# Early routing of the first two steps, held-back loads, a burst of eight gathers and six result buffers in a routed feed-forward kernel

### What does this kernel compute?

```python
def attn(dec, enc, w, b):                 # w: 2*512
    return (dec @ w[512:])[:, :, None] + (enc @ w[:512])[:, None, :] + b
def ffn(x, gate_w, expert_w):             # 8 experts, 512 x 512 each
    chosen = argmax(einsum('bsh,eh->bse', x, gate_w), -1)
    return x + einsum('bsef,bse->bsf', einsum('bsh,efh->bsef', x, expert_w), one_hot(chosen))
x = x + attn(layernorm(x), ctx, w, b)     # x, ctx: 32 x 512 x 512 float32
x = x + ffn(layernorm(x), gate_w, expert_w)
```

### What was edited?

The first two steps have their scores computed two parts a slot and are routed at slots 8, 8 and 9 of the step, not 10, 11 and 12. The weight work starts at slot 16, not 12. From the fifth half on, loads of ctx and x are issued on ScalarE's queue not before slot 18, one half a slot; the fourth halves are issued on SyncE's queue ahead of and behind the first weight transfer. Queue writes go four and four in two slots, not three, three and two. The first eight gathers stand together in the first gather slot. The result has six buffers, not four. Some work changes its order within a slot.

```diff
--- before.py
+++ after.py
@@ -36,11 +36,14 @@
 
 W_TOP = 13
 LN_SHIFT = 8
-IN_BUFS, X_BUFS, RES_BUFS = 3, 16, 4
+IN_BUFS, X_BUFS, RES_BUFS = 3, 16, 6
 W_HALF = HC * H
 W_BATCH_E = E // 2
 
 SCORE, ROUTED, RANKED, ENQUEUED, ROWS_AT = 6, 10, 11, 12, 16
+EARLY = {ROUTED: 8, RANKED: 8, ENQUEUED: 9}
+EARLY_STEPS = 2
+WEIGHTS_AT, HOLD = 16, 18
 GATHER, SQUARE, MIX, NORM, MULTIPLY, FINISH, SCATTER = 25, 28, 33, 34, 36, 37, 38
 STEPS = NG + 5
 
@@ -307,15 +310,31 @@
 
         def weights_at(u, offset):
 
-            return [e for e in range(E) if 12 + e + offset == u]
+            return [e for e in range(E) if WEIGHTS_AT + e + offset == u]
 
         def weights_batch_at(u, offset):
-            return [b for b in range(2) if 12 + W_BATCH_E * (b + 1) + offset == u]
+            return [b for b in range(2) if WEIGHTS_AT + W_BATCH_E * (b + 1) + offset == u]
 
         def step_at(u, offset):
 
             s, left = divmod(u - offset, TS)
             return s if left == 0 and 0 <= s < NS else None
+
+        def routing_at(u, stage):
+
+            s, early = step_at(u, stage), step_at(u, EARLY[stage])
+            if early is not None and early < EARLY_STEPS:
+                return early
+            return s if s is not None and s >= EARLY_STEPS else None
+
+        def scored_at(s, c):
+
+            return s * TS + SCORE + (c // 2 if s < EARLY_STEPS else c)
+
+        def loads_at(u, used):
+
+            return [m for m in range(IN_BUFS + 1, 2 * NS)
+                    if u == max(used((m - IN_BUFS) // 2, (m - IN_BUFS) % 2) + 1, HOLD + m - IN_BUFS - 1)]
 
         def rows_before(u):
 
@@ -334,24 +353,35 @@
             for k in range(2):
                 sp.dma_start(gates[:, k, :, :], heads).then_inc(heads_in, 16)
             sp.dma_start(bias[:, :], mlp_bias.partition_broadcast(P)).then_inc(bias_in, 16)
-            for s in range(2):
-                for m in (0, 1, 2)[2 * s:2 * s + 2]:
-                    sp.dma_start(c_in[:, m, :, :], ctxT[m // 2, m % 2]).then_inc(c_loaded[m], 16)
-                for m in (0, 1, 2)[2 * s:2 * s + 2]:
-                    sp.dma_start(x_in[:, m, :, :], xT[m // 2, m % 2]).then_inc(x_loaded[m], 16)
-                if s == 0:
-                    sp.dma_start(payload[:, :, :], pay).then_inc(pay_in, 16)
-                    sp.dma_start(no_rows[:, :], blank).then_inc(blank_in, 16)
+            sp.dma_start(no_rows[:, :], blank).then_inc(blank_in, 16)
+            def load_ctx(m):
+                sp.dma_start(c_in[:, m % IN_BUFS, :, :], ctxT[m // 2, m % 2]).then_inc(c_loaded[m % IN_BUFS], 16)
+
+            def load_x(m):
+                sp.dma_start(x_in[:, m % IN_BUFS, :, :], xT[m // 2, m % 2]).then_inc(x_loaded[m % IN_BUFS], 16)
+
+            load_ctx(0)
+            load_ctx(1)
+            load_x(0)
+            load_x(1)
+            sp.dma_start(payload[:, :, :], pay).then_inc(pay_in, 16)
+            load_ctx(2)
+            load_x(2)
 
             def alone(semaphore, value):
                 sp.wait_ge(semaphore, value)
                 sp.sem_inc(sp_waited, 1)
 
-            for e in range(E):
-                sp.dma_start(w_stage[e], w_T[e]).then_inc(w_in[e], 16)
+            alone(c_scored, 2)
+            load_ctx(3)
+            sp.dma_start(w_stage[0], w_T[0]).then_inc(w_in[0], 16)
+            alone(x_scored, 2)
+            load_x(3)
             alone(blank_in, 16)
             for j in range(TS):
                 sp.dma_start(queue[DUMMY + j * P:DUMMY + (j + 1) * P, :], no_rows[:, :]).then_inc(dummy_set, 16)
+            for e in range(1, E):
+                sp.dma_start(w_stage[e], w_T[e]).then_inc(w_in[e], 16)
 
             def end_queues():
                 alone(ends_set, 1)
@@ -410,15 +440,16 @@
                                         bounds_check=tokens_max, oob_is_err=False)\
                     .then_inc(stored[n % RES_BUFS], 16)
 
-            enqueues = ((0, 1, 2), (3, 4, 5), (6, 7))
-
             def slot(u):
-                for k, tiles in enumerate(enqueues):
-                    s = step_at(u, ENQUEUED + k)
+                for k in range(2):
+                    s = routing_at(u - k, ENQUEUED)
                     if s is not None:
-                        for j in tiles:
+                        for j in range(4 * k, 4 * k + 4):
                             enqueue(s, j)
-                if mix_on(u - GATHER):
+                if u == GATHER:
+                    for n in range(TS):
+                        gather(n)
+                if u >= GATHER + TS and mix_on(u - GATHER):
                     gather(u - GATHER)
                 if tile_on(u - SCATTER):
                     scatter(u - SCATTER)
@@ -521,17 +552,14 @@
                     split_high(e)
                 for e in weights_at(u, 1):
                     weights_sum(e)
-                for h in range(2):
-                    s = step_at(u, 2 * h + 2)
-                    if s is not None and 2 * s + h + IN_BUFS < 2 * NS:
-                        load_ctx(2 * s + h + IN_BUFS)
-                    s = step_at(u, SCORE + 2 * h + 2)
-                    if s is not None and 2 * s + h + IN_BUFS < 2 * NS:
-                        load_x(2 * s + h + IN_BUFS)
+                for m in loads_at(u, lambda s, h: s * TS + 2 * h + 1):
+                    load_ctx(m)
+                for m in loads_at(u, lambda s, h: scored_at(s, 2 * h + 1)):
+                    load_x(m)
                 s = step_at(u, 3)
                 if s is not None:
                     copy_enc_scores(s)
-                s = step_at(u, SCORE + 3)
+                s = routing_at(u + 1, ROUTED)
                 if s is not None:
                     copy_scores(s)
 
@@ -693,22 +721,25 @@
                     transpose_ln(n + 1)
                 if mix_on(u - MIX):
                     spread_enc(u - MIX)
-                s = step_at(u, RANKED)
+                s = routing_at(u, ROUTED)
+                if s is not None:
+                    transpose_scores(s)
+                s = routing_at(u, RANKED)
                 if s is not None:
                     rank_tokens(s)
-                s = step_at(u, ROUTED)
+                s = step_at(u, ROWS_AT)
                 if s is not None:
-                    transpose_scores(s)
+                    enc_to_rows(s)
                 k = half_at(u, SQUARE + 2)
                 if k is not None:
                     transpose_onehot(k)
                 s = step_at(u, 4)
                 if s is not None:
                     transpose_enc(s)
-                for c in range(HC):
-                    s = step_at(u, SCORE + c)
-                    if s is not None:
-                        score(s, c)
+                for s in range(max(0, (u - SCORE) // TS - 1), min(NS, u // TS + 1)):
+                    for c in range(HC):
+                        if scored_at(s, c) == u:
+                            score(s, c)
                 for c in range(HC):
                     s = step_at(u, c)
                     if s is not None:
@@ -716,9 +747,6 @@
                 s = step_at(u, SCORE)
                 if s is not None:
                     score_enc(s)
-                s = step_at(u, ROWS_AT)
-                if s is not None:
-                    enc_to_rows(s)
                 for b in weights_batch_at(u, 1):
                     transpose_sums(b)
                 for b in weights_batch_at(u, 2):
@@ -925,9 +953,9 @@
             def spread(ap):
                 return ap.unsqueeze(1).to_broadcast([P, TS, E])
 
-            def pick_full(g, all_routed):
+            def pick_full(g):
                 routed(min(g + 1, NS - 1), "counts")
-                tt(full_i[:, :], counts[:, :], table("ceil_add" if all_routed else "floor_add"), ALU.add)\
+                tt(full_i[:, :], counts[:, :], table("ceil_add" if g + 1 >= NS - 1 else "floor_add"), ALU.add)\
                     .then_inc(pick, 1)
                 picked(g, "full_i")
                 ts(full[:, :], full_i[:, :], 7, None, ALU.logical_shift_right).then_inc(pick, 1)
@@ -1035,25 +1063,27 @@
                     ALU.mult, ALU.add).then_inc(res_set, 1)
 
             def small(u):
-                g = (u - ENQUEUED - TS) // TS
-                picks = ENQUEUED + TS * (g + 1)
-                if 0 <= g < NG:
-                    if u == picks:
-                        pick_full(g, g + 1 >= NS - 1)
-                    if u == picks + 1:
-                        pick_experts(g)
-                    if u == picks + 2:
-                        pick_entries(g)
-                    if u == picks + 3:
-                        pick_done(g)
-                    if u == picks + 4:
-                        pick_scales(g)
+                s = routing_at(u, ROUTED)
+                if s is not None:
+                    choose(s)
+                s = routing_at(u, RANKED)
+                if s is not None:
+                    find_entries(s)
```

(13 more changed lines are left out.)

### Where does the old version spend its time?

One profiled execution on the slowest core, in us unless ns is written; L12 is line 12 of the kernel. 1 busy time (PEld: TensorE's weight loads), 2 busy tenths in 40 slices (PEclk: granted clock), 3 DMA queues, 4 the chain that ended last, 5 costly groups with the idle time before them and its releaser, 6 DMA issues.

```text
span 686.0 us, 14443 instructions
## 1 busy us (share of the span) xinstructions
PE 568.5 (83%) x3809; PEld 290.7 (42%) x3870; DVE 471.4 (69%) x1438; ACT 341.6 (50%) x671; POOL 420.8 (61%) x404
## 2 busy tenths in 40 slices
PE   4422444999899989898999999999989989999994
PEld 2111112554444445354445454444444545555552
DVE  4126964877586868586768686868678967787662
ACT  1046634555364645454545555555545655676650
POOL 4042575767567676667566677676747777567432
PEclk9975556999999999999999999999999999999998
DMA  8999367695958686676768585967533555343110
GB/s 310 418 393 359 123 232 239 172 316 163 328 160 272 223 262 228 211 259 219 275 185 310 178 310 162 323 178 259 164 131 102 155 125 186 115 153 111 73 78 12
DMA packets 59114, 145.29 MB, mean 212 GB/s; under 512 B 32796, under 2 KB 33180, under 8 KB 49824
## 3 DMA queue, kind: packets, MB, share of 16 engines
q0 software_dynamic: 25776, 67.54, 30.0%
q10 hardware_dynamic: 8352, 60.82, 26.0%
q1 hardware_dynamic: 24912, 16.01, 7.5%
HBM read 112.42 MB, written 35.83 MB: 216 GB/s over the span
## 4 chain that ended last, share of the span: by engine, by line
POOL 27%; DMA 24%; issue 19%; PE 17%; DVE 7%; SPq 3%; ACT 0%; POOLq 0%; DVEq 0%; ACTq 0%
POOL queue L392 13%; PE ps_mm L682 13%; DMA out<-res,meta 9%; POOL xb L402 7%; DMA meta<-queue 7%; POOL out L408 6%; DMA w_all<-in_w_T 6%; DVE w_all L797 2%; PE ps_lnT L661 2%; DMA queue<-payload,entry 2%; SPq L351 1%; DMA xb<-in_x,meta 1%; DVE res L1034 1%; PE ps_bcast L653 1%; DVE xb L1020 1%
## 5 line engine op out<-in xcount | busy, mean ns | idle before, releaser
L682 PE MATMUL ps_mm<-w_all,hiT 128*128 x1080 | 325.7, 383 | 1.1
L505 ACT ACTIVATE hiT<-ps_lnT 128x512 f16<-128x512 f32 x135 | 80.6, 597 | 255.9 <-PE ps_lnT L661 255.9
L682 PE MATMUL ps_mm<-w_all,loT 128*128 x540 | 206.2, 382 | 0.0
L392 POOL DMA_INDIRECT queue<-payload,entry x128 | 130.8, 1022 | 118.9 <-DVE payload L914 84.7
L1034 DVE SCALAR_TENSOR_TENSOR res<-ps_mm,pick_scale,xb 128x512 f32<-128x512 f32 x135 | 101.2, 750 | 133.6 <-PE ps_mm L682 80.2
L402 POOL DMA_INDIRECT xb<-in_x,meta x136 | 145.6, 1071 | 73.0 <-issue 38.9
L408 POOL DMA_INDIRECT out<-res,meta x135 | 137.3, 1017 | 65.0 <-issue 35.9
L682 PEld LDWEIGHTS ps_mm<-w_all,hiT 128*128 128x128 f16 x1080 | 100.8, 98 | 123.5 <-issue 23.8
L497 ACT ACTIVATE ln<-xb,ln_bias,rstd 128x512 f32<-128x512 f32 x135 | 108.4, 803 | 0.0
L475 ACT ACTIVATE junk<-xb,meta 128x512 bf16<-128x512 f32 x136 | 97.0, 713 | 18.7 <-DMA xb<-in_x,meta 18.7
L1020 DVE SCALAR_TENSOR_TENSOR xb<-xb,delta,ps_bcast 128x512 f32<-128x512 f32 x136 | 100.4, 738 | 2.2 <-PE ps_bcast L653 1.7
(11 more groups left out here) (113 smaller groups left out, 428.3 us busy)
## 6 DMA issues: line engine op xcount, KB each, us to landing
c_in<-in_ctxT ACTq DMA_DIRECT2D x29, 1024.0 KB, 6.0
x_in<-in_xT ACTq DMA_DIRECT2D x29, 1024.0 KB, 8.9
w_all<-in_w_T SPq DMA_DIRECT2D x8, 1024.0 KB, 38.7
c_in<-in_ctxT SPq DMA_DIRECT2D x3, 1024.0 KB, 14.0
x_in<-in_xT SPq DMA_DIRECT2D x3, 1024.0 KB, 16.9
meta<-queue SPq DMA_DIRECT2D x136, 3.0 KB, 6.9
xb<-in_x,meta POOLq DMA_INDIRECT x136
out<-res,meta POOLq DMA_INDIRECT x135
```

Of the source, the lines that this page charges most:

```text
L392: pool.indirect_dma_start(queue, bass.IndirectOffsetOnAxis(ap=entry[:, j:j + 1], axis=0), payload[:, s * TS + j, :], None, bounds_check=en ...
L505: nc.scalar.activation(hiT[:, n % 2, :], ps_lnT[:, :], ACT.Copy).then_inc(hi_set, 1)
L682: last = nc.tensor.matmul(ps_mm[:, n % 2, :], lhs[:, n % 2, xs], w[:, bass.ds(e, 1), here].rearrange("p a h -> p (a h)"), start=(k == 0), ...
```

### How long did it take before?

| | before |
|---|---|
| median of 3 | 686.99 us |
| profiled execution, its own time | 687.8 us |
| its span in the profile | 686.0 us |
| PE busy | 568.5 us (83%) |
| VectorE busy | 471.4 us (69%) |
| GpSimd busy | 420.8 us (61%) |
| ScalarE busy | 341.6 us (50%) |
| mean DMA rate | 212 GB/s |
| granted TensorE clock, mean | 0.936 |

### What was expected?

It took a filling pipeline as the bound until the first product at 120.88 us, then PE, 92% busy. 687 - 26 (start) - 6 (buffers) = 655 us, 8 in 10 between 641 and 673.

### What happened to the run time?

Change in run time: -3.9%.

The changed kernel takes 660.11 us (median of 4; the kernel before, measured beside it, 688.6 us, median of 4): a ratio of 0.961, 95% interval 0.957 to 0.965. That is 5 us above the predicted 655 us and inside the range. Ratios leave out single executions over 1.5% slower than the fastest of their kernel and medians do not, so a ratio can differ a little from the quotient of two medians.

A forecast was written before the change was run, and what follows sets the result against it.

The forecast's parts named there:

- The term of 6 us for the buffers: Behind the first product: six result buffers end most of VectorE's 38.2 us store waits; counted as 6 us.
- PE is 92% busy: After the first product: PE 92% busy, every tile about 4.4 us, so PE fills all but some 8%.
- The term of 26 us for the start: Pipeline start: second step's queue writes ahead of splits, gathers in one burst; first product near 95 us, not 120.88.
- about 12 were expected: Last split to first product: 31 us shrink to about 12, as the gathers are done under the splits.
- the queue writes that start at 91.06 us: Start, GpSimd: taken as the second step's eight, held behind the weight splits; the change moves them ahead.
- The 31 us from the last split to the first product: Start of the kernel before: stretch from the splits' end near 90 us to the first product at 120.88 us.
- some 16 MB lie ahead of the last one: Weight loading: held-back loads leave about 16 MB ahead of the last weights, which land at 45 to 52 us, not 57.
- not until 82: VectorE's weight splits: eight times 2.25 us with small operations between, ending near 82 us instead of 90.
- its strongest way to a slower kernel: Start: PE stands at third step's context, VectorE's weight work queues behind; first product 130 us, total 696 us; slower 0.03.
- The rate of 410 GB/s: Weight loading: estimated transfer rate of that stretch, from the page's rate row, landing the last weights at 45 to 52 us.
- The eighth gather before the change: Start, GpSimd: eighth gather issued at 116.44 us, after queue writes interleaved with gathers.
- The end moves with the first product: After the start: slots behind the first product hold the same work, so the end moves with its 26 us gain.

### Why the time was right and its parts were not

**The main cause is the number of result buffers.** With six buffers and nothing else changed the kernel took 657.5 us against 683.5 us on the same chip, a ratio of 0.965; the whole change has 0.961, and their intervals overlap. Taking the two extra buffers out of the changed kernel brought it to 673.9 us on that chip, where the changed kernel without its held-back loads took 656.7 us. Most of the saving lies behind the start: from 200 to 500 us the kernel before multiplies 68.0 tiles (4.41 us each), the changed one 72.4 (4.14 us), and in all it is one tile behind at 140 us, five ahead at 500 us, and ends 27 us sooner.

**How the buffers act.** GpSimd issues all indirect transfers in order. In the stretch of the kernel before that was followed through, a scatter behind five queue writes, two gathers and another scatter went out 11 us after its result and landed 7 us later, some 19 us in all with the issue itself, more than the four tiles of about 4.1 us after which its buffer is wanted again. VectorE stood up to 5.6 us, the routing behind it came late, and GpSimd then idled up to 5.0 us for that routing. Six buffers give about 25 us: VectorE's waits for stores went, and GpSimd's waits for the routing fell from 22.2 us in 300 us to 0.8 us with the buffers alone. In the changed kernel GpSimd still waits 16.7 us there, 2.2 us at most at once. Five buffers would give about 20.5 us for the 19 us (an estimate, five times 4.1 us); they were not tried.

**The predicted time** was 655 us, as 26 us from an earlier first product and 6 us from the buffers. The sum came out near the measured time by luck: its two terms were wrong in opposite ways, by about 20 us each.

**The term of 6 us for the buffers failed.** It measured about 25 us by itself. The prediction took "PE is 92% busy" for "PE is the bound", and so let the 38.2 us of VectorE's waits for stores between 200 and 500 us disappear into PE's work. Two readings were there against it. PE's idle 22.9 us in those 300 us was itself the size of the prize; with six buffers it is 6.9 us, 16 us less, and the stretches before 200 and after 500 us add to it. And the chain of waits over that stretch ran through the product line for 0.9%, and through GpSimd's three kinds of issue for 40%. With six buffers alone the product line has 30%, in the changed kernel 48%.

**The term of 26 us for the start failed at several steps.** The first product was to come near 95 us and came at 116.6 us. One step of it held: from the last split of the weights to the first product it is 8.6 us (108.0 to 116.6 us), as the first eight gathers are done by then; about 12 were expected. In the kernel before this stretch is 27.8 us, so it is 19.2 us shorter; but the splits end 15.0 us later (108.0 against 93.0 us), and 4.3 us are left.

- The prediction took the queue writes that start at 91.06 us for the second step's, and said that the change moves them ahead of the splits. They are the third step's; the second step's start at 62.93 us. Only two steps are routed early, so the third step's writes stayed: they start at 91.80 us in the changed kernel. The 31 us from the last split to the first product were misread too: the eighth split of the kernel before is not on its chain of waits and ends at 93.0 us:

```profile
90.69 2.35 DVE L797 SCALAR_TENSOR_TENSOR w_all<-w_all,w_scale 128x2048 f16<-128x2048 f32 x1
```

- The weights were to be usable by 45 to 52 us, because some 16 MB lie ahead of the last one. That count left out the later halves of ctx and x, which PE needs in slots ahead of the splits since every engine walks the slots in order. Waits of the changed kernel, 20 to 70 us:

```profile
PE ps_e L588 <- DMA c_in<-in_ctxT: 28.6, 3, 18.4
...
DVE enc_now L833 <- PE ps_e L596: 26.9, 2, 20.0
```

  PE stood 18.4 us at once for the third step's context, VectorE 20.0 us behind PE, and the weight work behind VectorE; the splits ran from 77 to 108 us, not until 82. This was the mechanism that the prediction named as its strongest way to a slower kernel; it happened, only not as far. Asking for that context sooner does not help much: with the hold taken away the first product came 2.5 us earlier, as the last weight, asked for at 46.0 us and not at 30.1, then lands at 70.6 us.
- The rate of 410 GB/s did not hold either. Before and after, 20 to 40 us:

```profile
20.00:40.00 20.00, 9.04 (x113) 3.85 (x113) 4.63 (x27) 4.52 (x5) 3.62 (x4) 1.00 1.02 420
```

```profile
20.00:40.00 20.00, 10.36 (x98) 4.49 (x98) 4.83 (x31) 0.86 (x2) 7.91 (x8) 0.52 1.03 292
```

  The transfer engines are as full (1.02 and 1.03) and move 292 GB/s, not 420. In the second stretch the early routing's eight queue writes are issued, each of 24-byte records, and the empty rows are written at the queues' end. In the kernel before, the first step's eight queue writes were issued from 35.5 to 45.6 us, and the rate from 40 to 60 us was still 396 GB/s, so such writes need not cost as much by themselves. Which of the small writes costs how much was not separated.
- The eighth gather before the change was put at 116.44 us. That was the eleventh: the eighth is at 109.37 us, and the ninth at 113.83 us. So the gathers of the first group held the start up less than the prediction said.
- "The end moves with the first product" failed. With the early part of the change undone (no step routed early, the weight work four slots sooner, no load held back) the first product came at 114.4 us, 6.5 us before that of the kernel before, and yet 4.0 tiles were done at 140 us and not 5.0. ScalarE squares the ninth tile's rows ahead of the third tile's normalising, so the ninth gather holds PE again. It waits for the third step's queue writes and came at 119.2 us in the changed kernel, 5.4 us later than before. The first product won 4.3 us and the second tile gave them back. Its matmuls start at 125.49 us in the changed kernel, with two in 1.06 us, and at 124.13 us in the kernel before, with two in 0.59 us:

```profile
125.49 1.06 PE L710 MATMUL ps_mm<-w_all,hiT 128*128 x2
```

```profile
124.13 0.59 PE L682 MATMUL ps_mm<-w_all,hiT 128*128 x2
```

  PE had stood 4.77 us for the third tile's normalised rows just before, and the granted clock from 125 to 129 us was 0.50, the level of 1.2 GHz, against 1.00, the level of 2.4 GHz, in the kernel before from 124 to 127 us. In a second profile of the changed kernel the first product came at 115.4 us, and it was level with the kernel before at 140 us, with 4.9 tiles against 5.0.

**What routing early and holding the loads back are worth** once six buffers are there: 660.4 us with them, 662.8 us without, on one chip, a gain of 0.4%. Six executions of each, set side by side, put it at 1.1 to 4.5 us (95%), so a gain of 1% or more is excluded. With four buffers, all of the change beside the buffers gained 1.2%, and issuing queue writes four and four alone gained 1.1%; with six buffers alone the kernel already takes 657.5 us, so little of that gain can be left there. The burst of eight gathers and the new order within the slots were not run by themselves.

### What carries over to other kernels?

A busy share of 92% on an engine does not make it the bound: read the chain of waits over the same stretch, and if the engine is hardly on it, its idle share is what can be won. Size a ring of result buffers by the time from a result to its landed store, with all that the issuing engine puts ahead of it, and not by the transfer alone. Take as the milestone of a pipeline's start not the first product but the point after which nothing stands still again, and count the inputs of every stage that in-order engines must pass to get there.

### What did the runs show of the hardware?

While VectorE split a weight (two inputs in SBUF, 2.34 us), GpSimd's indirect issues (DMAs whose rows are picked by a list) stretched from 1.0 us to as much as 2.9 us. GpSimd of the changed kernel, then VectorE:

```profile
98.90 0.97 POOL L422 DMA_INDIRECT queue<-payload,entry  x1 [0.30 <-issue]
100.18 2.55 POOL L422 DMA_INDIRECT queue<-payload,entry  x1 [0.30 <-issue]
103.04 2.88 POOL L422 DMA_INDIRECT queue<-payload,entry  x1 [0.30 <-issue]
106.22 2.67 POOL L422 DMA_INDIRECT queue<-payload,entry  x1 [0.30 <-issue]
```

```profile
99.55 2.34 DVE L825 SCALAR_TENSOR_TENSOR w_all<-w_all,w_scale 128x2048 f16<-128x2048 f32 x1
102.73 2.35 DVE L825 SCALAR_TENSOR_TENSOR w_all<-w_all,w_scale 128x2048 f16<-128x2048 f32 x1
105.70 2.34 DVE L825 SCALAR_TENSOR_TENSOR w_all<-w_all,w_scale 128x2048 f16<-128x2048 f32 x1
```

Each issue that begins inside a split ends 0.8 us after the split does; the one that begins ahead of a split, at 98.90 us, takes 1.0 us. The Trainium skill, page "SBUF — State Buffer", section "SBUF: two separate sides", says that VectorE and GpSimd share one pair of ports under an exclusive lock, and that a VectorE operation with two SBUF inputs holds it against a GpSimd operation that reads SBUF. The trace agrees, if an issue counts as an operation that reads SBUF, where its list of rows stands: 0.8 us from the split's end to the issue's end, three times. Moving the weight work later thus laid it over the third step's queue writes, eight in 17.1 us (91.80 to 108.89 us), on which the ninth gather waits. Five of the eight were stretched, by 7.0 us in all.

The kernel before also varied more from execution to execution than those with six buffers: 677.3 to 695.3 us in 13 on one chip, against 657.3 to 659.5 us in four of the kernel with six buffers alone. The cause of that was not looked into.
